# Six raw weight buffers for the expert blocks, and attention weights loaded among them

## The edit

The expert blocks' units take their raw buffers from a list of 17 entries over all six buffers. Units 2 and 3 are loaded into buffers 3 and 4 during the graph layer, where the attention raw weights were loaded; these are now loaded by SyncE's queue in the pass of block 8, after unit 9 has left buffer 4. Units 4 and 6 are issued when the graph layer is done, unit 5 when the shared expert's gate and up products are done, and the later units at other passes than before.

```diff
--- before.py
+++ after.py
@@ -63,7 +63,8 @@
 F_ = 2048
 MLP_UNITS = F_ // UH
 RAWS = 6
-BLOCK_RAWS = (0, 5, 1, 2)
+BLOCK_RAWS = (0, 1, 3, 4, 2, 5, 0, 1, 3, 4, 2, 5, 0, 1, 2, 5, 0)
+EXTRA_RAWS = (0, 1, 2, 5)
 MLP_RAWS = (0, 1, 3, 4)
 STAGED = 4
 
@@ -164,7 +165,7 @@
             h_hi=sb("h_hi", [P, 2, 1024], F32R), h_lo=sb("h_lo", [P, 2, 1024], F32R),
             vector_chain=Count(sem("vector_chain")), pool_chain=Count(sem("pool_chain")),
             raw_in=[sem(f"unit_raw{p}_arrived") for p in range(RAWS)],
-            extra_in={p: sem(f"unit_raw{p}_gathered") for p in BLOCK_RAWS},
+            extra_in={p: sem(f"unit_raw{p}_gathered") for p in EXTRA_RAWS},
             gate_h=sem("unit_gate_hi_ready"), gate_l=sem("unit_gate_lo_ready"),
             up_h=sem("unit_up_hi_ready"), up_l=sem("unit_up_lo_ready"),
             d_h=sem("unit_down_hi_ready"), d_l=sem("unit_down_lo_ready"),
@@ -222,7 +223,7 @@
 
     if u >= MLP_FIRST:
         return MLP_RAWS[(u - MLP_FIRST) % len(MLP_RAWS)]
-    return u if u < 3 else BLOCK_RAWS[(u - 3) % len(BLOCK_RAWS)]
+    return BLOCK_RAWS[u]
 
 
 def raw_arrived(g, u):
@@ -406,7 +407,9 @@
         sp.dma_start(g["rw"][:], i["router_w"].rearrange("(c p) e -> p c e", p=P)).then_inc(g["kv_in"], 16)
         unit_load(sp, g, 1)
         g["blocks"].clear(sp)
-        att.load(sp, i)
+        unit_load(sp, g, 2)
+        unit_load(sp, g, 3)
+        att.load_small(sp, i)
 
     def tensor(pe):
 
@@ -1056,18 +1059,22 @@
     def sync(sp):
 
         sp.wait_ge(g["graph_x"], T)
-        unit_load(sp, g, 2)
-        unit_load(sp, g, 3)
+        unit_load(sp, g, 4)
+        unit_load(sp, g, 6)
+
+        units.u_ps.wait(sp, 2 * units.groups)
         unit_load(sp, g, 5)
         for b in range(STAGED):
             blocks.stage(sp, b)
-
-        units.u_ps.wait(sp, 2 * units.groups)
-        unit_load(sp, g, 4)
+        unit_load(sp, g, 7)
         for b in range(BLOCKS):
-            u = b + 6
+            u = b + 8
             if u < SHARED + E_:
                 unit_load(sp, g, u)
+            if b == SHARED + E_ - 2:
+
+                slot_done(sp, g, 4)
+                att.load(sp, g["i"])
             if b + STAGED < BLOCKS:
                 blocks.stage(sp, b + STAGED)
             blocks.store(sp, b)
@@ -1083,8 +1090,9 @@
         blocks.place(pool)
         pool.wait_ge(g["d_h"], 4)
         for b in range(BLOCKS - 2):
-            if is_extra(b + 6):
-                blocks.load_extra(pool, b + 6)
+            for u in range(SHARED + E_, MLP_FIRST):
+                if b == u - (8 if u < SHARED + E_ + len(EXTRA_RAWS) else 7):
+                    blocks.load_extra(pool, u)
             blocks.split_down(pool, b + 4)
         blocks.bring_back(pool)
         for t in range(T):
@@ -1312,6 +1320,8 @@
         for k, (name, s) in enumerate((("WqT", self.q_in), ("WkT", self.q_in), ("Wo", self.v_in), ("Wv", self.v_in))):
             sp.dma_start(self.raw[:, k, :].rearrange("p (c o) -> p c o", c=DC),
                          i[name].rearrange("(c p) o -> p c o", p=P)).then_inc(s, 16)
+
+    def load_small(self, sp, i):
         sp.dma_start(self.A[:], i["A"].rearrange("(c p) r -> p c r", p=P)).then_inc(self.small_in, 16)
         sp.dma_start(self.ln1[:], i["ln1_w"]).then_inc(self.small_in, 16)
         sp.dma_start(self.ln2[:], i["ln2_w"]).then_inc(self.small_in, 16)
```

## What the kernel has to compute

```python
x = x + tanh(g_xattn[0]) * graph_layer(ctx, layernorm(x))      # top-k mask by a threshold search
x = x + tanh(g_ffn[0])   * moe(layernorm(x))
x = x + tanh(g_xattn[1]) * kv_layer(layernorm(x), ctx)
x = x + tanh(g_ffn[1])   * attention_and_mlp(x)                # 16 heads, then a gated MLP of 2048

def moe(x):                                                    # 8 experts, top 2, hidden 256; shared hidden 512
    topk_w, topk_idx = top_k(softmax(x @ router_w), 2)         # topk_w then divided by its sum
    routed = sum over the two experts e of a token: w * (silu(x @ w_gate[e]) * (x @ w_up[e])) @ w_down[e]
    return routed + (silu(x @ sw_gate) * (x @ sw_up)) @ sw_down
```

## Baseline

| | |
|---|---|
| time, median of 3 runs (range) | 434.62 us (432.77 to 435.08) |
| the profiled execution's own time | 435.5 us |
| its span; spans of the eight cores | 433.8 us; 419.2 to 433.8 us |
| busy PE / VectorE / ScalarE / GpSimd | 312.9 / 298.8 / 227.2 / 156.3 us |
| moved by the core's DMA engines | 69.93 MB, mean 161 GB/s |
| chain that ended last | PE 42%, DVE 22%, DMA 16% |

### Profiler output for the unedited kernel

One profiled execution on the slowest core, in us unless ns is written; L12 is line 12 of the kernel. 1 busy time (PEld: TensorE's weight loads), 2 busy tenths in 40 slices (PEclk: granted clock), 3 DMA queues, 4 the chain that ended last, 5 costly groups with the idle time before them and its releaser, 6 DMA issues.

```text
span 433.8 us, 5297 instructions; the slowest of 8 cores (419.2 to 433.8 us)
## 1 busy us (share of the span) xinstructions
PE 312.9 (72%) x1686; PEld 264.0 (61%) x1686; DVE 298.8 (69%) x662; ACT 227.2 (52%) x401; POOL 156.3 (36%) x312
## 2 busy tenths in 40 slices
PE   4500006799998958789740598797879689999997
PEld 2100005478776746577520478587779689999995
DVE  0799998656769876788443879452667965866663
ACT  2789992547536555454645336832056474535520
POOL 4377760427002223443106543563044502522300
PEclk9955556589999998989875586599668998999999
DMA  6899600436797998999105570078940038343001
GB/s 133 298 329 259 215 1 0 158 134 184 223 297 187 318 320 250 312 323 288 61 25 153 145 210 2 8 214 165 217 88 1 3 122 314 147 168 124 2 0 48
DMA packets 18651, 69.93 MB, mean 161 GB/s; under 512 B 3914, under 2 KB 4362, under 8 KB 14730
## 3 DMA queue, kind: packets, MB, share of 16 engines
q1 hardware_dynamic: 15984, 52.07, 40.2%
q0 software_dynamic: 2640, 17.53, 13.2%
HBM read 54.35 MB, written 10.49 MB: 149 GB/s over the span
## 4 chain that ended last, share of the span: by engine, by line
PE 42%; DVE 22%; DMA 16%; SPq 6%; issue 5%; POOL 4%; ACT 4%; ACTq 0%; POOLq 0%; DVEq 0%
PE bank L628 12%; DVE gr_junk L549 8%; DMA unit_raw<-in_moe_w,ro_weights_at 5%; PE bank L658 5%; SPq L1705 5%; DMA bl_kept<-rows_by_expert 4%; PE bank L999 3%; PE bank L1834 3%; PE bank L952 3%; DVE unit_lo L275 3%; DMA unit_raw<-in_moe_w 3%; PE bank L1928 3%; POOL rows_by_expert L880 2%; PE bank L1913 2%; POOL bl_back L913 2%
## 5 line engine op out<-in xcount | busy, mean ns | idle before, releaser
L275 DVE TENSOR_TENSOR unit_lo<-unit_raw,unit_hi 128x1024 fp32r<-128x1024 f32 x65 | 87.0, 1370 | 18.6 <-ACT unit_hi L266 13.5
L266 ACT ACTIVATE unit_hi<-unit_raw 128x1024 fp32r<-128x1024 f32 x50 | 50.0, 1051 | 19.2 <-DMA unit_raw<-in_moe_w,ro_weights_at 11.2
L275 POOL TENSOR_TENSOR unit_lo<-unit_raw,unit_hi 128x1024 fp32r<-128x1024 f32 x10 | 25.0, 2503 | 58.6 <-ACT unit_hi L266 58.6
L1018 POOL CAST unit_hi<-unit_raw 128x1024 fp32r<-128x1024 f32 x13 | 17.4, 1342 | 76.4 <-PE bank L999 76.4
L434 PE MATMUL bank<-ident,gr_sim 128*128 128x128 f32 x32 | 6.6, 401 | 47.5 <-DVE gr_sim L571 47.5
L628 PE MATMUL bank<-ml_xT_hi,unit_hi 128*128 128x256 f32 x128 | 37.0, 289 | 0.0
L628 PE MATMUL bank<-ml_xT_hi,unit_lo 128*128 128x256 f32 x128 | 36.8, 287 | 0.0
L462 ACT ACTIVATE gr_junk<-gr_sim,gr_mid 128x512 bf16<-128x512 f32 x48 | 34.7, 723 | 3.9 <-POOL gr_mid L504 1.7
L628 PE MATMUL bank<-ml_xT_lo,unit_hi 128*128 128x256 f32 x128 | 36.7, 287 | 0.0
L434 PEld LDWEIGHTS bank<-ident,gr_sim 128*128 128x128 f32 x32 | 6.5, 313 | 47.7 <-issue 47.7
L999 PE MATMUL bank<-unit_hi,bl_hT_hi 128*128 128x512 f32 x30 | 15.0, 499 | 17.5 <-DVE bl_hT_lo L986 17.5
(11 more groups left out here) (335 smaller groups left out, 996.3 us busy)
## 6 DMA issues: line engine op xcount, KB each, us to landing
unit_raw<-in_moe_w SPq DMA_DIRECT2D x10, 1536.0 KB, 10.5
unit_raw<-in_mlp_w SPq DMA_DIRECT2D x8, 1536.0 KB, 8.3
rows_by_expert<-bl_kept SPq DMA_DIRECT2D x1, 3840.0 KB, 28.0
bl_kept<-rows_by_expert SPq DMA_DIRECT2D x15, 256.0 KB, 9.3
outputs_by_expert<-bl_out SPq DMA_DIRECT2D x15, 256.0 KB, 4.7
at_K<-h_hi SPq DMA_DIRECT2D x8, 256.0 KB, 4.8
unit_hi<-in_values POOLq DMA_DIRECT2D x1, 1056.0 KB, 9.0
unit_lo<-in_values POOLq DMA_DIRECT2D x1, 1056.0 KB, 12.0
```

What stands on the lines that cost most here:

```text
L266: act.activation(g["w_hi"][buffer_of(u)][:, part], raw[:, part], ACT.Copy).then_inc(ready, 1)
L275: return eng.tensor_tensor(g["w_lo"][buffer_of(u)][:, part], g["raw"][raw_of(u)][:, part], g["w_hi"][buffer_of(u)][:, part].bitcast(F32), ...
L1018: pool.tensor_copy(self.g["w_hi"][buffer_of(u)][:, DOWN], self.g["raw"][raw_of(u)][:, DOWN]).then_inc(self.g["d_h"], 1)
```

## Measured

Change in run time: +3.5%.

The changed kernel takes 450.36 us (median of 10 runs, 447.20 to 452.53) where the kernel before took 434.38 us (10 runs, 432.77 to 436.46): a ratio of 1.0354, 95% interval 1.0322 to 1.0387. That is 16 us slower.

A forecast was written before the change was run, and what follows sets the result against it. Transfer engines, not TensorE, were taken to bound the expert blocks: 27.0 MB at 316 GB/s is 85 us from 115.7, plus a 22 us tail, ending about 220 instead of 226.3 us; so 428.5 us, range 420 to 436.

The forecast's parts named there:

- 27.0 MB: Queue bytes from 115.7 us until block 12's rows land: units 17.3, stagings 3.4, stores 2.1, attention weights 4.2 MB.
- at 316 GB/s: Expert blocks: 27.0 MB at this rate take 85 us, so block 12's rows land at 201 us, or 196.
- The prediction's own way to slower: Queues hold only 281 GB/s: block 12's rows land at 212, blocks end at 234, kernel 442 us; any slower result: 0.14.
- 22 us: Estimated tail from block 12's rows landing to the blocks' end, against 19.6 us before from the last weights' landing.
- Behind the blocks nothing changed: After the expert blocks: nothing changes, so blocks ending 6 us earlier make the kernel 428.5 us instead of 434.6.
- The deeper buffers: In the expert blocks, they were to issue the gathers one or two blocks earlier.
- the wait for unit 4: Expert blocks before: a 12.2 us wait for unit 4's weights, landing at 127.8 us; loading ahead was to remove it.
- three waits for transfers: Expert blocks before: unit 4's weights until 127.8 us, a block's staged rows until 164.1, last gathered weights until 206.7.

## Looking back

### Why the prediction was wrong

The prediction said 428.5 us, 6 us faster, and the kernel takes 450.36 us, 16 us slower.

**The main cause.** The attention weights' 4.2 MB were issued on SyncE's queue while the expert blocks ran, in the pass of block 8, ahead of the transfer that stages block 12's rows (fetches its 128 rows from a table in DRAM). Done alone, on the kernel before, this move made 452.45 us of 434.09, a ratio of 1.0446; the changed kernel without that load stood at 0.9996 of the kernel before. So the load is the whole loss. Issued at the same moment from ScalarE's queue it left a ratio of 1.0145 instead of 1.0354: about 9 of the 16 us are its place in SyncE's queue. The other 6 us or so went with the load itself: its bytes, which share the engines with the last gathers and the rows wherever they are queued, and in that run also ScalarE's time for the issues (3.4 us on core 2), which no run tells apart. Why the place cost so much is read from the trace, and no run tested it alone: the last gathers of expert weights, on GpSimd's queue, ran beside it. From 186 to 202 us the gathers' queue and SyncE's moved 406 and 418 packets, but 4.52 and 0.85 MB (core 2, after), so the rows behind the load landed only after the gathers were done.

**The bytes were counted right.** The prediction expected 27.0 MB from 115.7 us until block 12's rows land. Core 2 moved 26.6 MB from 115 to 210 us (217 x 26 + 316 x 24 + 256 x 13 + 315 x 32 GB/s x us).

**The step that failed: "at 316 GB/s", so rows at 201 or 196 us.** The sum let the queues carry all these bytes at 316 GB/s, the best stretch of the old kernel, and so had block 12's rows 9 to 14 us too early: the mean was 280 GB/s, and the rows landed at 210.1 us. The queues were not filled throughout: 217 GB/s until 141 us, and 256 from 165 to 178 us, where the gathers of units 13 and 14 were issued 16.6 us apart (core 2, after; the second waits until unit 10 has left its buffer):

```profile
160.93 1.75 POOL L893 DMA_INDIRECT unit_raw<-in_moe_w,ro_weights_at  x1 [0.16 <-issue]
...
177.49 1.10 POOL L893 DMA_INDIRECT unit_raw<-in_moe_w,ro_weights_at  x1 [5.56 <-DVE unit_lo L276]
```

The next 10 MB, attention weights and the last three gathers, then all fell together into 178 to 210 us. The prediction's own way to slower, 281 GB/s with the rows at 212 us, met the rate and the landing, though its rate was a mean over the kernel before and not worked out from these holes. It got a chance of 0.14 with all other ways to slower, the range left its 442 us out, and it fell 8 us short of the measured time.

**The tail was sized too small as well.** 22 us were estimated from the rows' landing to the end of the blocks; core 2 took 27.3 us (210.1 to 237.4). Three whole blocks still had to run at about 5.6 us each, and the last two also wait for ScalarE to split the query weights. Behind the blocks nothing changed, as the prediction said: on cores 0 to 3, 204.0 us from the last store to the end, against 204.5 before.

**The gain was real, but local.** The deeper buffers did what was expected until the load: the wait for unit 4 went, and blocks ran at 5.6 us instead of 7.1, which put core 2 6.5 us ahead at block 7. In the kernel's time nothing of this shows even without the load. Without it the blocks end 5.8 us earlier on the mean of the cores, in one execution of each kernel, and the slowest core, which is the metric, ends where it did (431.2 against 431.4 us on the mean of the executions). Part of this may be that the kernel without the load fetches two of the weights behind the blocks, about 2 us in the profiles; how much the rotation would bring by itself is open, and so is why the slowest core gains nothing. So the step of the prediction from the wait for unit 4 that goes to 6 us less of the kernel's time is not borne out by any run.

**A wait that was not counted.** The prediction read three waits for transfers in the blocks of the kernel before. The chain of core 2 has a fourth, for gathered weights, between the one for rows and the last one:

```profile
169.89 11.18 DMA unit_raw<-in_moe_w,ro_weights_at
```

The sum does not use it, but it shows the gathers holding the blocks more than once.

**What the profile before would have told.** Where the load was, during the graph layer, the chain of waits has no transfer in it (core 2, before, 5.8 to 107.8 us). It was moved among the blocks' own transfers, at a DMA share of 0.94 (181 to 207 us, core 2, before), and in front of a transfer with a deadline some 12 us away: block 12's rows were staged at 184.0 us and first used at 196.4. A sum of bytes does not see that; the order of the issues in the one queue does.

### What to carry to other kernels

Before moving a large load into a stretch that is bound by transfers, look at what is issued behind it on the same queue and when that is needed; a small transfer with a deadline belongs on another queue (here that took back about 9 of 16 us) or, which no run tried, ahead of the load. Look also at the packet sizes of the queues that run beside it: the total rate can be full while the queue that matters gets a sixth of it. A bandwidth sum needs the mean rate of the stretch with its holes, not the best slice. And when blocks get faster only until one point, read the time of each block's store: it shows where the lead is lost.

### What the hardware showed

The issue of one 256 KB staging held SyncE for 19.60 us once 4.2 MB of loads were queued ahead of it on the same queue (core 2, after). In the kernel before, the longest issue of a single staging took 1.00 us on core 2 and 2.19 us on any core. The store of block 8, behind it in the program, was held too: its result was ready at 182.7 us, and its issue came at 200.16 us.

Two queues with work shared the engines by packets, not by bytes. From 186 to 202 us, on core 2 of the changed kernel, GpSimd's gathers and SyncE's queue moved 406 and 418 packets, but 4.52 and 0.85 MB. With the loads in ScalarE's queue three queues had work in the same stretch, and moved 365 (gathers), 366 (ScalarE) and 320 packets (SyncE), or 4.09, 0.75 and 0.57 MB. The Trainium skill (DMA: Bandwidth & Descriptors, "Queues, rings and completion order") says that each engine takes turns between the queues that have work, a packet at a time, and these counts agree with it.

With the loads issued from ScalarE's queue, the issue of block 12's staging took 0.93 us instead of 19.60 (core 2), and the kernel's ratio was 1.0145 instead of 1.0354. The Trainium skill (Trainium Kernel Development and Optimization, "Key Constraints") says that "issuing from several engines concurrently only saves the sequencer's issue time". The trace agrees that issue time was saved, and here it was 18.7 us. It does not bear out the "only": beside the gathers, from 186 to 202 us, the queues of SyncE and ScalarE together moved 1.32 MB, where SyncE's alone had moved 0.85 MB. So the second queue gave turns of its own as well, and the measurement decides; how much of the kernel's gain is issue time and how much the rows' place, no run tells apart.
